# Relative attention: the softmax shift moved from VectorE to GpSimd and ScalarE

### What does this kernel compute?

```python
# relative attention, as the kernel has to compute it (q, k, v: 16 heads of 8 channels)
scores = q @ k.T / sqrt(8)                     # 512 x 512 for each head and sequence
bias[i, j] = (q @ Wr.T + br)[i, clip(j - i, -128, 128) + 128]
w = softmax(scores + bias, axis=-1)            # exp(s - max(s)) / sum
x = x + w @ v
```

### What was edited?

GpSimd's operation takes heads 0, 1 and 2 (1536 columns) and waits for three maxima. It computes maximum minus `t` instead of `t` minus maximum. Head 3 goes to ScalarE, which computes -1 times `t` plus the maximum, at the end of its step, for the step two ahead. The exponential is taken with scale -1, which turns the sign back. VectorE subtracts nothing any more; the transposes of heads 2 and 3 wait for ScalarE's semaphore instead of VectorE's.

```diff
--- before.py
+++ after.py
@@ -3102,7 +3102,7 @@
         far_added = st.sem("far_added")
         max_done = st.sem("max_done")
         shifted_p = st.sem("shifted_p")
-        shifted_v = st.sem("shifted_v")
+        shifted_a = st.sem("shifted_a")
         turned_ready = st.sem("turned_ready")
         exp_done = st.sem("exp_done")
         values_ready = st.sem("values_ready")
@@ -3276,8 +3276,8 @@
 
                 def shift(n):
 
-                    pool.wait_ge(max_done, 4 * n + 2)
-                    pool.tensor_tensor(t[:, n % 4, 0:2], t[:, n % 4, 0:2], bc(mx[:, n % 4, 0:2], T), ALU.subtract
+                    pool.wait_ge(max_done, 4 * n + 3)
+                    pool.tensor_tensor(t[:, n % 4, 0:3], bc(mx[:, n % 4, 0:3], T), t[:, n % 4, 0:3], ALU.subtract
                                        ).then_inc(shifted_p, 1)
 
                 for n in range(FIRST, LAST):
@@ -3381,7 +3381,7 @@
                     if pair == 0:
                         pe.wait_ge(shifted_p, n + 1)
                     else:
-                        pe.wait_ge(shifted_v, 2 * n + 2)
+                        pe.wait_ge(shifted_a, n + 1)
                     for e in range(2):
                         for j in range(TILES):
                             ins = pe.transpose(ps[:, e, j * 128:(j + 1) * 128], t[:, n % 4, 2 * pair + e, j * 128:(j + 1) * 128],
@@ -3460,8 +3460,14 @@
                     a_.wait_ge(turned_ready, 2 * n + pair + 1)
                     if n >= PTB:
                         a_.wait_ge(values_done, n - PTB + 1)
-                    a_.activation(pT[:, n % PTB, 2 * pair:2 * pair + 2], psR[ring["T", n, pair] % RING][:], ACT.Exp
+                    a_.activation(pT[:, n % PTB, 2 * pair:2 * pair + 2], psR[ring["T", n, pair] % RING][:], ACT.Exp,
+                                  scale=-1.0
                                   ).then_inc(exp_done, 1)
+
+                def shift(n):
+                    a_.wait_ge(max_done, 4 * n + 4)
+                    a_.activation(t[:, n % 4, 3], t[:, n % 4, 3], ACT.Identity, bias=mx[:, n % 4, 3:4], scale=-1.0
+                                  ).then_inc(shifted_a, 1)
 
                 def gather(n):
 
@@ -3502,6 +3508,8 @@
                     if live(n + AHEAD):
                         take_biases(n + AHEAD, 0)
                         take_biases(n + AHEAD, 1)
+                    if live(n + SHIFT):
+                        shift(n + SHIFT)
 
             @block.vector
             def _(v):
@@ -3591,20 +3599,12 @@
                                 v.wait_ge(stored, 16 * b)
                         v.tensor_tensor(xo[:, it], o[:, it % 2], xt[:, it], ALU.add).then_inc(out_done, 1)
 
-                def shift(n):
-
-                    for g in (2, 3):
-                        v.wait_ge(max_done, 4 * n + g + 1)
-                        v.tensor_scalar(t[:, n % 4, g], t[:, n % 4, g], mx[:, n % 4, g:g + 1], None, ALU.subtract
-                                        ).then_inc(shifted_v, 1)
-
                 for n in range(FIRST, LAST):
                     if task(n):
                         misc(n)
                     if live(n + LEAD):
                         highest(n + LEAD, 0)
                         highest(n + LEAD, 1)
-                        shift(n + LEAD)
 
 
 NCON = {"L0": 4, "L1": 7, "L2": 3}
```

### Where does the old version spend its time?

The page is one execution under the profiler, slowest core; times in us unless marked ns, Lnnn a source line. Parts: engine busy times, 40 slices in busy tenths (PEclk is TensorE's granted clock), DMA queues, the critical chain, the costliest instruction groups (busy, mean ns, idle before and its releaser), DMA issues. The chain is left out here.

```text
span 4919.6 us, 77235 instructions
## 1 busy us (share of the span) xinstructions
PE 3340.6 (68%) x26231; PEld 2158.0 (44%) x26270; DVE 2694.7 (55%) x6795; ACT 1713.1 (35%) x3357; POOL 1934.8 (39%) x2130
## 2 busy tenths in 40 slices
PE   7916888987948853898985866264446644888655
PEld 4913666665745641343432654262246431222334
DVE  4525999996424654545442657253336524777661
ACT  1703555552532111544441213041024112666411
POOL 4855555452763434333321435450144341111114
PEclk9957999997978975999996987576557656999765
DMA  4536888884441041223213023330043332111134
GB/s 146 87 69 204 264 246 255 263 254 156 104 56 42 14 136 54 64 53 72 54 43 91 7 55 101 120 55 27 30 120 80 92 81 83 56 61 57 58 85 93
DMA packets 478913, 490.19 MB, mean 100 GB/s; under 512 B 48294, under 2 KB 436333, under 8 KB 476205
## 3 DMA queue, kind: packets, MB, share of 16 engines
q1 hardware_dynamic: 399980, 407.81, 27.6%
q0 software_dynamic: 75104, 71.31, 8.2%
q10 hardware_dynamic: 3456, 6.29, 0.3%
HBM read 304.13 MB, written 211.44 MB: 105 GB/s over the span
## 5 line engine op out<-in xcount | busy, mean ns | idle before, releaser
L3280 POOL TENSOR_TENSOR a_t<-a_t,a_mx 128x1024 f32<-128x1024 f32 x128 | 242.3, 1893 | 352.2 <-DVE a_mx L3563 352.0
L1704 DVE TENSOR_REDUCE a_mx<-a_psR 128x2 f32<-128x1024 f32 x256 | 300.9, 1219 | 100.5 <-PE a_psR L1543 89.3
L3463 ACT ACTIVATE a_pT<-a_psR 128x1024 f32<-128x1024 f32 x256 | 256.5, 1023 | 238.5 <-PE a_psR L3387 236.8
L1635 ACT ACTIVATE a_pT<-a_psR 128x1024 f32<-128x1024 f32 x256 | 260.9, 1024 | 220.2 <-PE a_psR L1561 216.6
L3563 DVE CUSTOM_DVE_ANT_0 a_t<-a_psR,a_pos 128x512 f32<-128x512 f32 x512 | 321.9, 682 | 25.9 <-PE a_psR L3361 17.5
L3387 PE MATMUL a_psR<-a_ident,a_t 128*128 128x128 f32 x2048 | 282.2, 288 | 55.1 <-DVE a_mx L3563 54.2
L3387 PEld LDWEIGHTS a_psR<-a_ident,a_t 128*128 128x128 f32 x2048 | 232.4, 146 | 111.3 <-DVE a_mx L3563 72.4
L4338 POOL DMA_INDIRECT X<-m_ys,m_xi x156 | 245.0, 1570 | 54.3 <-issue 44.7
L1230 DVE TENSOR_REDUCE a_mx<-a_psR 128x1 f32<-128x512 f32 (+1 forms) x256 | 147.4, 618 | 174.0 <-PE a_psR L1012 173.5
L938 POOL TENSOR_SCALAR_AFFINE_SELECT a_pT<-a_pT 128x256 f32<-128x256 f32 (+1 forms) x192 | 104.1, 542 | 340.6 <-ACT a_pT L1117 339.1
L1117 ACT ACTIVATE a_pT<-a_psR 128x384 f32<-128x384 f32 (+1 forms) x384 | 181.1, 523 | 117.2 <-PE a_psR L1032 101.7
(11 more groups left out here) (550 smaller groups left out, 8917.6 us busy)
## 6 DMA issues: line engine op xcount, KB each, us to landing
PR<-a_rp SPq DMA_DIRECT2D x128, 512.0 KB, 5.1
a_pos<-PR SPq DMA_DIRECT2D x64, 768.0 KB, 6.6
a_pos<-PR SPq DMA_DIRECT2D x64, 512.0 KB, 5.6
a_spreadi<-INV SPq DMA_DIRECT2D x32, 512.0 KB, 8.3
XS<-in_XS_fill_dram SPq DMA_DIRECT2D x6, 2574.0 KB, 12.8
m_xs<-XS SPq DMA_DIRECT2D x24, 528.0 KB, 5.5
r_wgu<-in_L_wgu_dram SPq DMA_DIRECT2D x64, 192.0 KB, 2.4
XR<-in_XR_fill_dram SPq DMA_DIRECT2D x2, 5070.0 KB, 19.1
```

The lines of the kernel that those rows point to most:

```text
L1635: a_.activation(pT[:, n % PTB, 2 * pair:2 * pair + 2], psR[x % RING][:], ACT.Exp).then_inc(exp_done, 1)
L1704: v.tensor_reduce(mx[:, u // 4 % 2, u % 4, 2 * pair:2 * pair + 2], psR[x % RING][:], AX.X, ALU.max, negate=True).then_inc(max_done, 1)
L3280: pool.tensor_tensor(t[:, n % 4, 0:2], t[:, n % 4, 0:2], bc(mx[:, n % 4, 0:2], T), ALU.subtract).then_inc(shifted_p, 1)
L3463: a_.activation(pT[:, n % PTB, 2 * pair:2 * pair + 2], psR[ring["T", n, pair] % RING][:], ACT.Exp).then_inc(exp_done, 1)
```

### What were the times without the change?

| | before |
|---|---|
| median of 3 runs | 4902.43 us (4898.69 to 4926.91) |
| the profiled execution | 4921.25 us, span 4919.6 us |
| mean granted TensorE clock over the span | 0.798 |
| GpSimd's subtractions (128) | 419.4 to 1141.4 us of the span (starts) |
| VectorE's subtractions (256) | 420.5 to 1143.5 us of the span (starts) |
| VectorE's subtraction, shortest / median / longest | 472 / 967 / 1182 ns |
| PE granted clock, 800 to 1000 us | 0.93 |

### Faster or slower?

The edit cost 1.0% of the run time.

| | before | after |
|---|---|---|
| median | 4902.43 us (4898.69 to 4926.91, 5 runs) | 4957.84 us (4951.03 to 4962.64, 5 runs) |
| ratio after / before | | 1.0101, 95% interval 1.0082 to 1.012 |
| span of the profiled execution | 4919.6 us | 4961.0 us |
| GpSimd's subtractions, first to last start | 419.4 to 1141.4 us | 420.4 to 1189.3 us |
| one step: that stretch / 127 | 5.69 us | 6.05 us |

The kernel became 1% slower; the medians differ by 55.4 us. The two profiled executions differ by 41.4 us in their spans, as the one of the kernel before lay further above its median. The difference lies in the relative attention: 0.37 us per step more, 46.9 us from its first subtraction to its last.

The account below looks back on a forecast made before the run. VectorE and TensorE were taken to bound the relative attention together; ending TensorE's wait for VectorE, 0.37 us per step or 47 us over 128 steps, gave 4855. The prediction was 4858 us, between 4822 and 4893.

Parts of the forecast that it names:

- TensorE and VectorE bound the stage together: Relative attention, 5.69 us per step: no engine full, VectorE busy 181 and TensorE 180 of 200 us, the two bounding it together.
- 1.66 us per step leave VectorE and about 3.5 us remain: VectorE in each relative-attention step: the change takes away 116.2 us in 70 steps, 1.66 us per step, leaving about 3.5.
- the far additions' stretching by GpSimd: VectorE's far additions, now beside GpSimd's work, may be stretched by it; no size given, as 1.66 us were freed.
- ScalarE's operation is hidden: ScalarE's new 512-column operation, about 0.59 us, stands behind the bias copies, two steps ahead, where ScalarE otherwise waits for transposes.
- The prediction's way to a slower kernel: ScalarE's new operation exposed ahead of the exponentials: 0.22 us per step, 28 us, so 4930; slower by over 1% had 0.07.
- TensorE's wait of 0.37 us per step ends, 47 us: TensorE's idle time before its transposes, waiting for VectorE's maxima, 25.7 us in 70 steps, ends: 47 us over 128 steps.
- the prediction's caution about the DMA engines: With steps of 5.3 us the DMA engines' share goes from 0.83 to 0.89; later loads turn some gain into VectorE's wait.

### Why was the prediction wrong?

The forecast was 4858 us, between 4822 and 4893; the kernel took 4957.84.

The main cause: VectorE's far additions stand still while GpSimd's subtraction is at work. A far addition corrects 128 far columns of `pos` for one head, four in three of four steps; its tensors lie in SBUF, and GpSimd's subtraction reads and writes SBUF too. The change made that subtraction longer (1.89 to 2.75 us) and started it one maximum later, so that it ends about 2.2 us after VectorE's last maximum (808.75 to 810.97 us in one step) instead of 0.8 (803.91 to 804.66). The 384 far additions went from 129.5 to 301.8 us. That gave back 172 of the 210 us that VectorE's subtractions had cost. Splitting GpSimd's operation into three, each begun at its own maximum, with every engine keeping its heads, cut the far additions to 193.3 us and took the kernel from 4958 to 4895 us.

- **That TensorE and VectorE bound the stage together held.** After the change too, TensorE's loss is its wait for VectorE's maxima: 54.2 us in the stage before, 94.6 after, 40 us more, beside 41 us more in the profiled span.
- **That 1.66 us per step leave VectorE and about 3.5 us remain is the step that failed.** VectorE was busy 181.5 of 200 us before and 167.4 after; with steps of 5.69 and 6.05 us that is 5.2 us per step before and 5.1 after, not 3.5. The prediction did name the far additions' stretching by GpSimd, and set it aside without a size because 1.66 us were freed; its 3.5 us hold them at the mean of 0.405 us that they had before. In one step of the changed kernel the first of the four lasted 2.45 us instead of 0.34, until just after GpSimd's subtraction had ended (811.12 and 810.97 us). The warning lay in the trace before: VectorE's subtraction took 0.47 us at its shortest, 0.97 in the median and up to 1.18, so that part of the 1.66 us was itself a wait for GpSimd. Taking the subtraction away did not take that wait away. It passed to the next operation, and it grew with GpSimd's operation: with two, three and four heads on GpSimd in one operation and the rest on ScalarE the kernel took 4881, 4958 and 5090 us.
- **Why slower, and not merely no gain.** Take the gap from the end of a step's last maximum to the start of the next step's first one. In one such gap of the kernel before VectorE's two subtractions took 1.62 us (817.09 to 818.71 us); in one of the changed kernel the first far addition alone lasts 2.1 us longer than it would undisturbed. Summed over the stage from the traces, the 95 gaps with far additions in them took 315.6 us before and 356.1 after, 40.5 of the 47 us lost; with GpSimd's operation split into three they took 288.7. The maxima themselves took 321.9 us in both kernels. Ahead of every fourth step, that of a sequence's last 128 query rows, there are no far additions. There VectorE did save the whole subtraction, but in the changed kernel it then waited for TensorE, 2.85 us until 828.38 us in one such step, and these 32 gaps took 93.5 us instead of 87.0. VectorE's waits for scores and for the last transposes grew from 29.1 to 81.7 us in all. This account of the rhythm is read from the traces and was not tried by itself.
- **That ScalarE's operation is hidden held,** though it took 0.74 us and not 0.59. In the changed kernel the transposes that need its result began at least 3.1 us after it had ended. With two such operations per step and two heads on GpSimd the kernel took 4881 us, under the 4906 before. With head 3 back on VectorE and none on ScalarE it took 5010. The prediction's way to a slower kernel, ScalarE's operation exposed (4930 us), thus had the right direction for a wrong reason.
- **That TensorE's wait of 0.37 us per step ends, 47 us, was not borne out either with a short GpSimd operation.** The kernel with two heads on GpSimd and two on ScalarE, whose GpSimd operation is as long and as early as before, gained 24.9 us. TensorE's wait for maxima fell there from 54.2 to 38.9 us only, while VectorE's wait for loads rose from 59.4 to 99.2 us and the DMA engines were busy 0.88 of the time from 800 to 1000 us instead of 0.83. That fits the prediction's caution about the DMA engines; no run changed the transfers alone.

The Trainium skill, "SBUF — State Buffer", section "Who interferes with whom", states that a VectorE instruction with two SBUF inputs contends with a GpSimd instruction that reads SBUF, that VectorE in a two-port mode, which `tensor_scalar` can enter, contends with GpSimd too, and that the one that comes second blocks wholly. The runs agree: the first far addition, with two SBUF tensors as inputs, lasted 2.45 us in one step instead of 0.34; and with head 3 on VectorE its subtraction took 2.46 us in the median, against 0.47 at its shortest in the kernel before, and ended 0.28 us behind GpSimd's operation in one step. The same section's rule that an instruction with one SBUF input outside those modes does not contend agrees as well: the operation that adds `pos` to scores in PSUM, partly beside GpSimd's subtraction, took 682 ns in the mean before and after.

### What carries over to other kernels?

Work moved from VectorE to GpSimd was not gone from VectorE here, as VectorE's next operations read and write SBUF: in such a case reckon, for each step, how long GpSimd's operation still runs after VectorE's last operation that is not held up, and put that whole time in front of the next one. Starting GpSimd's work earlier, in smaller pieces, beside VectorE operations with a PSUM input, was worth 63 us here, though the pieces were longer in sum. Where an instruction of one shape has a wide gap between its shortest and its median duration (0.47 and 0.97 us here), look for a wait inside its busy time; here that wait did not leave with the instruction.

### What was not expected of the hardware?

Which VectorE operations GpSimd holds up was sharper than thought. With all four heads on GpSimd the addition of the residual, `a_xo` from two SBUF tensors, took 2004 ns in the mean, while the multiplication `a_o` before it, of the same 128 x 128 but with one input in PSUM, took 291 ns, as in the other kernels. In the changed kernel, too, the addition took 1.07 us in the median, against 0.29 before. With four heads on GpSimd:

```profile
L3589 DVE TENSOR_TENSOR a_xo<-a_o,a_xt 128x128 f32<-128x128 f32 x26 | 52.1, 2004 | 4.5 <-DVE a_o L3582 4.5
...
L3582 DVE TENSOR_TENSOR a_o<-a_psX,a_ri 128x128 f32<-128x128 f32 x26 | 7.6, 291 | 0.9
```

GpSimd's subtraction costs about 0.855 us for each further 512 columns (1.893, 2.748 and 3.60 us for 1024, 1536 and 2048), and about 0.18 us besides; as single operations of 512 columns it took 1.05 us each. ScalarE's operation of 512 columns took 0.74 us from SBUF, and its copy of 512 columns from PSUM 0.59.
